# FFN output projection made transposed, with the projection weights stationary and the activations moving

### What is the reference?

```python
# K = 2 of E = 8 experts a token, H = 512, cap = int(1.2 * 2 * 1024 // 8) = 307 slots an expert
h = jnp.einsum('eti,eih->eth', einp2, w_c_fc) + b_c_fc
g = jnp.einsum('eti,eih->eth', einp2, w_gate) + b_gate
o = jnp.einsum('eth,eho->eto', jax.nn.silu(h * g), w_c_proj) + b_c_proj
...
sel = eo[i, p]                                # the rows of o of a token's two experts
return jnp.sum(pr[..., None] * sel, axis=1)   # weighted by the router
x = _layernorm(x + ffn(x))
```

### What does the change do?

The projection of an expert is one accumulation of four matmuls over 308 columns, with a 128x128 block of the projection weights stationary and the activations moving; its result has features on partitions. Two of the four are issued at the expert's second point and two at its third. ScalarE copies the result out of PSUM with the bias as a per-partition operand, ahead of its gate copy at the fourth point. At that point, after the hidden pair, TensorE transposes it in three pieces of 104 slots into the same PSUM bank, and VectorE copies these out without a bias. The bias is loaded as 128x8 columns in place of a broadcast of 128x1024. The zeroing of 128x2496 elements becomes one of the new buffer, 128x624. The tables for the gathers and the last LayerNorm are moved by some points: seven quarters of earlier batches are finished in the last period in place of six.

```diff
-PROJECTIONS = ({1: (0,), 2: (1,), 3: (2,)}, {2: (0,), 3: (1, 2)})
+PROJECTIONS = {1: 0, 2: 1}
-GATHERS_LAST = {**{p: (2, 12 + p) for p in range(0, 4)}, **{p: (1, p - 4) for p in range(4, 20)}}
+GATHERS_LAST = {**{p: (2, 10 + p) for p in range(0, 6)}, **{p: (1, p - 6) for p in range(6, 22)}}
...
-            def project(b, e, part):
-                if part == 0:
-                    pe.wait_ge(hidden_made, nth(b, 2 * E, 2 * e + 2))
-                    if e or later(b):
-                        pe.wait_ge(o_copied, nth(b, E, e))
...
-                for c in range(HC):
-                    mm = nc.tensor.matmul(ps_o[0:PART, P * part:P * part + P],
-                                          hidden[:, e % 2, c, PART * part:PART * part + PART], proj_sb[:, e, c, :],
+            def project(b, e, i):
+                pe.wait_ge(hidden_made, nth(b, 2 * E, 2 * e + i + 1))
+                if i == 0 and (e or later(b)):
+                    pe.wait_ge(o_copied, nth(b, E, e))
...
+                for c in range(2 * i, 2 * i + 2):
+                    mm = nc.tensor.matmul(ps_o[:, 0:COLS], proj_sb[:, e, c, :], hidden[:, e % 2, c, :],
                                           start=(c == 0), stop=(c == HC - 1))
+                if i == 1:
+                    mm.then_inc(oT_made, 1)
+            def turn_out(b, e):
+                pe.wait_ge(oT_copied, nth(b, E, e + 1))
+                for part in range(PARTS):
+                    mm = nc.tensor.transpose(ps_o[0:PART, P * part:P * part + P],
+                                             oT_sb[:, e % 2, PART * part:PART * part + PART], ident[:, :])
+                mm.then_inc(o_made, 1)
...
+            def copy_outT(b, e):                                  # ScalarE
+                act.wait_ge(oT_made, nth(b, E, e + 1))
...
+                nc.scalar.activation(oT_sb[:, e % 2, 0:COLS], ps_o[:, 0:COLS], ACT.Identity,
+                                     bias=bproj_sb[:, e:e + 1]).then_inc(oT_copied, 1)
...
+                    if j == 3 and (e > 0 or b > 0):
+                        copy_outT(*((b, e - 1) if e else (b - 1, E - 1)))
                     gate_copy(b, e, j)
...
-                nc.vector.tensor_tensor(o_sb[:, c % OUT_RING, :, :],
-                                        ps_o[0:PART, 0:PARTS * P].rearrange("p (i d) -> p i d", d=P),
-                                        bproj_sb[0:PART, e:e + 1, :].to_broadcast([PART, PARTS, P]), ALU.add)\
-                  .then_inc(o_copied, 1)
+                nc.vector.tensor_copy(o_sb[:, c % OUT_RING, :, :],
+                                      ps_o[0:PART, 0:PARTS * P].rearrange("p (i d) -> p i d", d=P)).then_inc(o_copied, 1)
```

More of the change, by code:

```diff
@@ L110 @@
 VECTOR_ROUTE = {0: [("norm", 4)], 1: [("norm", 5)], 4: [("top", 0)], 5: [("top", 1), ("choice", 0)], 8: [("rows", 0)]}
[L112 to L118, removed]
+VECTOR_COMBINE = {28: [("gather_sum", 1, 0)], 31: [("final_norm", 1, 0)], 1: [("gather_sum", 2, 1)],
+                  3: [("final_norm", 2, 1)], 5: [("gather_sum", 2, 2)], 7: [("final_norm", 2, 2)],
+                  9: [("gather_sum", 2, 3)], 13: [("final_norm", 2, 3)]}
+VECTOR_COMBINE_LAST = {1: [("gather_sum", 2, 1)], 3: [("final_norm", 2, 1)], 5: [("gather_sum", 2, 2)],
+                       7: [("final_norm", 2, 2)], 9: [("gather_sum", 2, 3)], 11: [("final_norm", 2, 3)],
+                       13: [("gather_sum", 1, 0)], 15: [("final_norm", 1, 0)], 17: [("gather_sum", 1, 1)],
+                       19: [("final_norm", 1, 1)], 21: [("gather_sum", 1, 2)], 23: [("final_norm", 1, 2)],
+                       25: [("gather_sum", 1, 3)], 27: [("final_norm", 1, 3)]}
 POOL_MIX = {15: [("rstd", 2)], 17: [("rstd", 3)], 26: [("rstd", 4)], 31: [("rstd", 5)]}
@@ L122 @@
 SCATTER_FROM = 9
-GATHERS = {**{p: (2, 12 + p) for p in range(0, 4)}, **{p: (1, p - 4) for p in range(4, 9)},
-           **{p: (1, p - 20) for p in range(25, 32)}}
-GATHERS_LAST = {**{p: (2, 12 + p) for p in range(0, 4)}, **{p: (1, p - 4) for p in range(4, 20)}}
[L127 to L132, removed]
-PROJECTIONS = ({1: (0,), 2: (1,), 3: (2,)}, {2: (0,), 3: (1, 2)})
+GATHERS = {**{p: (2, 10 + p) for p in range(0, 6)}, **{p: (1, p - 6) for p in range(6, 9)},
+           **{p: (1, p - 22) for p in range(25, 32)}}
+GATHERS_LAST = {**{p: (2, 10 + p) for p in range(0, 6)}, **{p: (1, p - 6) for p in range(6, 22)}}
+POOL_COMBINE = {28: [(1, 0)], 1: [(2, 1)], 5: [(2, 2)], 9: [(2, 3)]}
+POOL_COMBINE_LAST = {1: [(2, 1)], 5: [(2, 2)], 9: [(2, 3)], 13: [(1, 0)], 17: [(1, 1)], 21: [(1, 2)], 25: [(1, 3)]}
+OUT_STORES = {0: [(2, 0), (2, 1), (2, 2)], 2: [(2, 3)]}
+OUT_STORES_LAST = {0: [(2, 0), (2, 1), (2, 2)], 1: [(2, 3)], 2: [(1, 0)], 3: [(1, 1)], 4: [(1, 2)], 5: [(1, 3)]}
+PROJECTIONS = {1: 0, 2: 1}
 SLOT_TURNS = {6: (0, 3), 18: (0, 4), 28: (1, 0), 29: (1, 1), 30: (1, 2)}
@@ L200, in time_mix_moe @@
         bgate_sb = sb("bgate_sb", [P, E, HC])
-        bproj_sb = sb("bproj_sb", [P, E, P])
+        bproj_sb = sb("bproj_sb", [P, E])
         x_in = sb("x_in", [P, 2, TILES, P])
@@ L234, in time_mix_moe @@
         prod = sb("prod", [P, 2, HC, COLS])
-        hidden = sb("hidden", [P, 2, HC, SLOTS])
+        hidden = sb("hidden", [P, 2, HC, COLS])
+        oT_sb = sb("oT_sb", [P, 2, SLOTS])
         o_sb = sb("o_sb", [PART, OUT_RING, PARTS, P])
@@ L332, in time_mix_moe @@
         hidden_made = sem("hidden_made")
+        oT_made = sem("oT_made")
+        oT_copied = sem("oT_copied")
         o_made = sem("o_made")
@@ L422, in _ @@
                 load_expert(e)
-            sp.dma_start(bproj_sb[:, :, :], b_proj.rearrange("e a d -> (e a d)").partition_broadcast(P))\
-              .then_inc(bproj_in, 16)
+            with nc.allow_non_contiguous_dma("per-feature columns"):
+                sp.dma_start(bproj_sb[:, :], b_proj.rearrange("e a d -> d (e a)")).then_inc(bproj_in, 16)
             for e in range(E):
@@ L610, in hidden_pair @@
                     nc.tensor.matmul(ps, lo[:, e, chunk], slotT_hi[:, cols], start=False, stop=True).then_inc(made, 1)
-            def project(b, e, part):
-                if part == 0:
-                    pe.wait_ge(hidden_made, nth(b, 2 * E, 2 * e + 2))
-                    if e or later(b):
-                        pe.wait_ge(o_copied, nth(b, E, e))
-                if not later(b) and e == 0 and part == 0:
+            def project(b, e, i):
+                pe.wait_ge(hidden_made, nth(b, 2 * E, 2 * e + i + 1))
+                if i == 0 and (e or later(b)):
+                    pe.wait_ge(o_copied, nth(b, E, e))
+                if not later(b) and e == 0 and i == 0:
                     pe.wait_ge(proj_in, 16 * E)
                     pe.wait_ge(x_added, step(1, 3))
-                for c in range(HC):
-                    mm = nc.tensor.matmul(ps_o[0:PART, P * part:P * part + P],
-                                          hidden[:, e % 2, c, PART * part:PART * part + PART], proj_sb[:, e, c, :],
+                for c in range(2 * i, 2 * i + 2):
+                    mm = nc.tensor.matmul(ps_o[:, 0:COLS], proj_sb[:, e, c, :], hidden[:, e % 2, c, :],
                                           start=(c == 0), stop=(c == HC - 1))
-                if part == PARTS - 1:
-                    mm.then_inc(o_made, 1)
+                if i == 1:
[6 more added lines that the diff above has]
+                mm.then_inc(o_made, 1)
             def period(b):
@@ L634, in period @@
                             stages[name](b + 1, n)
[L635 to L640, removed]
+                    if e > 0 or b > 0:
+                        owner, done = (b, e - 1) if e else (b - 1, E - 1)
+                        if j in PROJECTIONS:
+                            project(owner, done, PROJECTIONS[j])
+                        if j == 3:
+                            turn_out(owner, done)
                     if point in SLOT_TURNS:
@@ L660, in _ @@
                 period(b)
-            for part in range(PARTS):
-                project(B - 1, E - 1, part)
+            for i in range(2):
+                project(B - 1, E - 1, i)
+            turn_out(B - 1, E - 1)
         @block.scalar
@@ L740, in silu @@
                 if e >= 2 or later(b):
+                    act.wait_ge(oT_made, nth(b, E, e - 1))
+                nc.scalar.activation(hidden[:, e % 2, 2 * i:2 * i + 2, :], prod[:, e % 2, 2 * i:2 * i + 2, :],
+                                     ACT.Silu).then_inc(hidden_made, 1)
+            def copy_outT(b, e):
+                act.wait_ge(oT_made, nth(b, E, e + 1))
+                act.wait_ge(bproj_in, 16)
+                if e >= 2 or later(b):
                     act.wait_ge(o_made, nth(b, E, e - 1))
-                nc.scalar.activation(hidden[:, e % 2, 2 * i:2 * i + 2, 0:COLS], prod[:, e % 2, 2 * i:2 * i + 2, :],
-                                     ACT.Silu).then_inc(hidden_made, 1)
+                nc.scalar.activation(oT_sb[:, e % 2, 0:COLS], ps_o[:, 0:COLS], ACT.Identity,
```

(9 more changed lines are left out.)

### What does the profiler show before the change?

The page is one execution under the profiler, slowest core; times in us unless marked ns, Lnnn a source line. Parts: engine busy times, 40 slices in busy tenths (PEclk is TensorE's granted clock), DMA queues, the critical chain, the costliest instruction groups (busy, mean ns, idle before and its releaser), DMA issues.

```text
span 392.5 us, 6793 instructions
## 1 busy us (share of the span) xinstructions
PE 322.8 (82%) x2171; PEld 273.4 (70%) x2171; DVE 268.3 (68%) x846; ACT 159.0 (41%) x292; POOL 209.1 (53%) x245
## 2 busy tenths in 40 slices
PE   6976777776999999999999999989999898794000
PEld 2434454244988969999798899989999797794000
DVE  6698887386875877979788778794556755751244
ACT  2624431222655544545446454345554443451000
POOL 4536764876024564334646557637757667201674
PEclk9998866888999999999999999899999998998555
DMA  7763176114013113211111162123272132121112
GB/s 240 216 58 107 55 214 175 41 36 145 3 31 96 36 47 107 73 41 46 49 43 49 56 168 61 42 58 99 77 190 72 37 99 74 40 61 33 42 51 67
DMA packets 53058, 31.73 MB, mean 81 GB/s; under 512 B 12704, under 2 KB 48807, under 8 KB 53024
## 3 DMA queue, kind: packets, MB, share of 16 engines
q1 hardware_dynamic: 47840, 22.99, 21.5%
q0 software_dynamic: 4096, 8.06, 7.3%
q10 hardware_dynamic: 1088, 0.26, 0.3%
HBM read 18.92 MB, written 12.71 MB: 81 GB/s over the span
## 4 chain that ended last, share of the span: by engine, by line
PE 53%; DVE 14%; POOL 11%; issue 11%; DMA 5%; ACT 4%; POOLq 0%; DVEq 0%; SPq 0%; ACTq 0%
PE ps_o L622 18%; POOL picked L1114 4%; POOL slot_rows L1084 3%; PE pair0g L608 2%; PE bank L489 2%; PE pair1g L608 2%; PE bank L499 2%; PE bank L497 2%; PE bank L587 2%; DVE prod L998 2%; PE pair0g L610 2%; PE pair0g L609 2%; PE bank L469 2%; PE pair0h L610 2%; PE pair0h L608 2%
## 5 line engine op out<-in xcount | busy, mean ns | idle before, releaser
L622 PE MATMUL ps_o<-proj_sb,hidden 128*104 128x128 f32 x768 | 98.6, 277 | 2.8 <-DVE o_sb L1007 2.1
L622 PEld LDWEIGHTS ps_o<-proj_sb,hidden 128*104 128x104 f32 x768 | 91.7, 172 | 5.0 <-issue 2.5
L1114 POOL DMA_INDIRECT picked<-expert_rows,row_from x64 | 66.4, 1037 | 53.6 <-DVE prod L998 18.8
L1084 POOL DMA_INDIRECT slot_rows<-x_ln,row_to x64 | 71.6, 1119 | 42.8 <-DVE prod L998 24.4
L735 ACT ACTIVATE gate_s<-pair0g,bgate_sb 128x308 f32<-128x308 f32 x64 | 33.1, 517 | 82.4 <-PE pair0g L610 82.4
L998 DVE SCALAR_TENSOR_TENSOR prod<-pair1h,bfc_sb,gate_s 128x308 f32<-128x308 f32 x64 | 33.9, 530 | 24.0 <-ACT gate_s L735 22.5
L998 DVE SCALAR_TENSOR_TENSOR prod<-pair0h,bfc_sb,gate_s 128x308 f32<-128x308 f32 x64 | 34.0, 532 | 22.6 <-ACT gate_s L735 20.8
L742 ACT ACTIVATE hidden<-prod 128x616 f32<-128x616 f32 x64 | 45.5, 710 | 8.7 <-DVE prod L998 8.6
L735 ACT ACTIVATE gate_s<-pair1g,bgate_sb 128x308 f32<-128x308 f32 x64 | 32.9, 514 | 21.0 <-PE pair1g L610 20.4
L608 PE MATMUL pair1g<-slotT_hi,gate_hi 128*128 128x308 f32 x64 | 26.3, 411 | 4.4 <-DVE prod L998 4.4
L608 PE MATMUL pair0g<-slotT_hi,gate_hi 128*128 128x308 f32 x64 | 26.1, 408 | 0.9 <-DVE prod L998 0.5
(11 more groups left out here) (148 smaller groups left out, 721.2 us busy)
## 6 DMA issues: line engine op xcount, KB each, us to landing
slot_x<-slot_rows SPq DMA_DIRECT2D x20, 256.0 KB, 3.6
expert_rows<-o_sb SPq DMA_DIRECT2D x32, 156.0 KB
x_in<-in_L_attn_h SPq DMA_DIRECT2D x4, 512.0 KB, 5.6
prod<-in_L_ffn_w_gate SPq DMA_DIRECT2D x8, 256.0 KB, 2.7
prod<-in_L_ffn_w_c_fc SPq DMA_DIRECT2D x8, 256.0 KB, 3.0
proj_sb<-in_L_ffn_w_c_proj SPq DMA_DIRECT2D x8, 256.0 KB, 5.7
out<-picked SPq DMA_DIRECT2D x16, 128.0 KB, 2.1
slot_rows<-slot_x SPq DMA_DIRECT2D x5, 256.0 KB, 4.5
```

The lines of the kernel that those rows point to most:

```text
L622: mm = nc.tensor.matmul(ps_o[0:PART, P * part:P * part + P], hidden[:, e % 2, c, PART * part:PART * part + PART], proj_sb[:, e, c, :], sta ...
L1084: nc.gpsimd.indirect_dma_start(out=slot_rows, out_offset=bass.IndirectOffsetOnAxis(ap=row_to[:, c:c + 1], axis=0), in_=x_ln[:, b % RING, c ...
L1114: nc.gpsimd.indirect_dma_start(out=picked[:, j, k, :], out_offset=None, in_=expert_rows[b % 2], in_offset=bass.IndirectOffsetOnAxis(ap=row ...
```

### How long did it take before?

| what | before |
|---|---|
| median of three runs | 393.72 us |
| the profiled execution: time / span | 394.24 us / 392.5 us |
| TensorE (PE) matmul busy | 322.8 us (82%) |
| VectorE (DVE) busy | 268.3 us (68%) |
| ScalarE (ACT) busy | 159.0 us (41%) |
| GpSimd (POOL) busy | 209.1 us (53%) |
| projection matmuls, line 622: 768 passes | 98.6 us busy, 2.8 us idle before them |
| eviction of the projection, line 1007: 32 times | 17.5 us busy, 548 ns each, 6.6 us idle before them |
| PE share of the chain that ended last | 53% |

### What was predicted before the run?

The prediction took TensorE to bound the kernel where the change acts. From 393.7 us it subtracted 7.0 for shorter projections, added 1.5 for waits and subtracted 0.5 at the end: 387.7 us, range 383.5 to 392.5 us.

### Faster or slower?

The kernel now needs 2.9% more time.

The kernel takes 404.69 us (median of 8 runs, 403.61 to 406.0) against 393.4 us for the kernel before (8 runs beside it). The ratio is 1.0291 with a 95% interval of 1.0262 to 1.0319: 11.3 us slower. The profiled execution took 405.44 us, with a span of 403.7 us.

What follows compares the result with a forecast made beforehand.

Steps and rivals of the forecast that it cites:

- TensorE bounds the kernel where the change acts, busy 74.62 of 75 us: First FFN stretch: TensorE busy 74.62 of 75 us at full clock, VectorE working 57.90 and ScalarE 38.58 us.
- In the last period the chain of waits still runs through TensorE's projection matmuls: Last period: TensorE has some idle time, but the chain of waits still passes through its projection matmuls.
- Eight passes of 308 columns and three transposes in place of 24 passes of 128 save 0.22 us an expert: Each expert's projection on TensorE: 2.61 us becomes 2.39 us, saving 0.22 us, or 7.0 us over 32 experts.
- Take off 1.5 us for waits on ScalarE and VectorE: Saving reduced by 1.5 us: TensorE's transposes sometimes wait for ScalarE's copy, and VectorE's slack shrinks with a shorter period.
- ScalarE's copy hides behind a hidden pair of 0.86 us: Before the transposes: ScalarE's added 0.52 us copy is mostly hidden by a hidden pair of about 0.86 us.
- The end gains 0.5 us: Very end of the kernel: half the projection no longer waits for the last Silu, a gain of about 0.5 us.
- The strongest way to slower: ScalarE's copy delays gate copies in three experts of four, 399.2 us: The copy's 0.52 us reaches TensorE in three experts of four, 5.5 us more, 399.2 us; chance of slower 0.12.

### Why the kernel became slower and the prediction was wrong

The prediction said 387.7 us (383.5 to 392.5), 78% for faster; the kernel took 404.69 us.

**The main cause.** An expert has four points. In the first two of the four batches' periods, where time mixing is woven into the FFN, the kernel before issued a third of an expert's projection at the third point and two thirds at the fourth. The change issues the new matmuls at the second and third and leaves three transposes at the fourth. The old matmuls had kept TensorE busy for 1.66 us at the fourth point while VectorE did a product, a mixing step and the copy out of the single PSUM bank, 3.66 us in a row. With three transposes in their place, TensorE runs ahead and then waits for VectorE: 9.4 us for the bank in these periods, where it had waited for nothing longer than 0.2 us. The two periods became 9.7 us longer, of 11.3 us in all.

That the places alone can cost this much is shown without the new form. The kernel before with all its old projection matmuls moved to the third point, none at the fourth, and nothing new on ScalarE, took 403.8 us, and these periods 10.6 us more. With its three parts at the second, third and fourth points it took 397.6 us, and these periods 5.7 us more. When the new form issued both halves at the third point, 3.3 us came back (401.6 us) and the wait turned into one for VectorE's product, at the same places as in the old form with nothing at the fourth point. The wait follows VectorE's lateness, not the bank. So 3.3 of the 9.7 us are the early start; that the other 6.4 us are the emptied fourth point is inferred from the old form, as no run of the new form kept matmuls there. ScalarE's new copy has a small share: in the third expert of each of these periods it makes VectorE's product 0.42 us later, but in the sixth and seventh the product is as prompt as before, and TensorE still comes 1.4 us earlier against it.

The Trainium skill, in "Perfetto Trace Analysis", section "Optimization Strategies", says that where the matmul engine idles for others, the engines that hold up the critical path are what to work on. The trace agrees in so far as TensorE idled 17.0 us before the new projection matmuls for VectorE's copies: its busy time fell by 6.5 us and the kernel grew by 11.3. No run here made VectorE's own work shorter.

**The second part.** In the last two periods an expert without long waits did gain (5.80 us in place of 6.21), and a wait ate the gain. Output stores stood in the store queue behind an expert's store that waits for VectorE; GpSimd's gathers waited 7.4 and 7.2 us for them, and in the last period a reciprocal root behind those gathers kept VectorE waiting 6.6 us and TensorE as long. With these stores issued first the kernel after took 392.7 us, 12 us less, and the gain of the last two periods then made up for the whole loss of the first two. The same edit gave the kernel before 1.9 us. The tables that the change moved are neither needed nor enough for the result: on the old form they gave 394.9 us, and the new form with the old tables took 406.4 us. How the 12 us divide between the form and the tables stays open.

Point by point:

- *TensorE bounds the kernel where the change acts, busy 74.62 of 75 us.* Right of the kernel before, wrong as a licence to subtract. The busy share says nothing of how far behind VectorE is. With 1.34 us less at the fourth point (1.66 to 0.32) the order of the waits turned, although VectorE was busy only 57.90 of 75 us.
- *In the last period the chain of waits still runs through TensorE's projection matmuls.* So it did before. In the kernel after, one expert of that period took 14.3 us in place of 6.2, behind the store, the gathers and VectorE.
- *Eight passes of 308 columns and three transposes in place of 24 passes of 128 save 0.22 us an expert.* The passes were right: 0.26 us each, forecast 0.26. In undisturbed experts of the third period the gain was larger than forecast, 6.21 to 5.80 us and 6.22 to 5.77 us; what the rest of it is stays open. In the first two periods little of it showed: the second and third experts took 0.2 us more (8.49 for 8.24, 10.03 for 9.81), with 0.25 us of wait for ScalarE's copy and three groups of projection work where there had been two, and only the sixth took 0.17 us less (11.48 for 11.65).
- *Take off 1.5 us for waits on ScalarE and VectorE.* This is the step that failed. By the sum's own terms the first two periods should have gained 3.5 us; they lost 9.7 us, so the waits and the changed order cost 13.2 us there. In the last two, 0.2 us gained in place of 3.5 makes 3.3 us more: 16.5 us in all where the sum had 1.5. The prediction weighed the length of the new work and not where the old work had stood. Its sum has no term for the old parts at the third and fourth points, behind which VectorE caught up, nor for a start at the second point. Nor did it follow the output store from the queue through GpSimd to VectorE.
- *ScalarE's copy hides behind a hidden pair of 0.86 us.* Nearly right: TensorE waited 3.6 us for it in the whole kernel, 12 times, at most 0.6 us.
- *The end gains 0.5 us.* Not seen: from the last point to the end it took 40.2 us, in place of 39.5.
- *The strongest way to slower: ScalarE's copy delays gate copies in three experts of four, 399.2 us.* Slower it was, but by another main cause. In the first two periods the delay reached VectorE's product in one expert of eight, by 0.42 us, and a kernel with no such copy lost as much.

### What carries over to other kernels?

Before matmuls are moved in a woven schedule, ask what other engine's run they cover where they stand: from the same timeline take the length of that run and where it begins against TensorE's next piece of work, and hold it against what TensorE will still have there. A single buffer shows such lateness first, but asking for it a point later gave back only 3.3 of 9.7 us here and handed the wait to the next thing that the late engine makes. In a queue that issues in order, a store that others wait for should not stand behind one that waits for a busy engine: this order cost the kernel before 1.9 us and the kernel after, with its other form and other tables, 12 us.

With both edits of placement, the projection a point later in the mixing periods and the stores first, the new form took 389.5 us, 1.2% below the kernel before. Not tried: leaving one half of the projection at the fourth point of the mixing periods and transposing a point later. That it would bring back the rest is argued, not shown.

### What did the runs show of the hardware?

Nothing in the hardware's own behaviour was out of line with the rows read beforehand. A float32 pass of 308 columns took 0.26 us, as the 0.43 us of one with 512 columns says, and VectorE's copy out of the bank takes as long without the bias (547 ns) as the addition took with it (548 ns).
